# Attention over 64 pairs of heads: a pair's projection, rotation and first scores in other places of four engines' programs

**Profile.** One profiled execution on the slowest core, in us unless ns is written; L12 is line 12 of the kernel. 1 busy time (PEld: TensorE's weight loads), 2 busy tenths in 40 slices (PEclk: granted clock), 3 DMA queues, 4 the chain that ended last, 5 costly groups with the idle time before them and its releaser, 6 DMA issues. The chain is left out here.

```text
span 1897.8 us, 30011 instructions
## 1 busy us (share of the span) xinstructions
PE 1453.4 (77%) x9624; PEld 1086.2 (57%) x9624; DVE 1270.5 (67%) x2666; ACT 1059.4 (56%) x2657; POOL 681.2 (36%) x688
## 2 busy tenths in 40 slices
PE   3699638965997136946999999999999999985790
PEld 3599613444997126934555555555555555555790
DVE  5665357656653665543888888888888888884551
ACT  5366425443665343643666666666666676664460
POOL 0386377002873744361122222222222222220526
PEclk8699858976999557956999999999999999995795
DMA  6122411010222223210000000000000000001223
GB/s 205 34 70 72 148 38 37 1 48 21 70 73 51 69 57 101 64 49 3 1 1 1 1 1 1 1 1 1 1 1 1 1 1 1 1 1 45 56 57 90
DMA packets 75497, 70.02 MB, mean 37 GB/s; under 512 B 12320, under 2 KB 67632, under 8 KB 75088
## 3 DMA queue, kind: packets, MB, share of 16 engines
q1 hardware_dynamic: 62032, 40.82, 7.0%
q0 software_dynamic: 13312, 27.29, 6.3%
HBM read 42.89 MB, written 25.17 MB: 36 GB/s over the span
## 5 line engine op out<-in xcount | busy, mean ns | idle before, releaser
L626 POOL DMA_INDIRECT m_xg<-xn_rows,m_row_of x224 | 253.0, 1129 | 378.3 <-POOLq L461 274.5
L670 ACT ACTIVATE m_hid<-m_h_ps,m_wb 128x128 f32<-128x128 f32 x896 | 255.7, 369 | 133.7 <-PE m_h_ps L696 133.2
L644 DVE COPY m_wb<-l_experts 128x1156 f32 x224 | 188.1, 842 | 166.3 <-DVE m_ys L656 154.6
L696 PE MATMUL m_h_ps<-m_xg_t,m_wb 128*128 128x128 f32 x1792 | 243.8, 280 | 1.8 <-ACT m_xg_t L664 1.0
L704 PE MATMUL m_y_ps<-m_wb,m_hid 128*128 128x128 f32 x1792 | 238.4, 276 | 1.4 <-ACT m_hid L670 1.4
L696 PEld LDWEIGHTS m_h_ps<-m_xg_t,m_wb 128*128 128x128 f32 x1792 | 224.2, 197 | 3.8 <-issue 2.6
L704 PEld LDWEIGHTS m_y_ps<-m_wb,m_hid 128*128 128x128 f32 x1792 | 219.5, 193 | 2.1 <-ACT m_hid L670 2.1
L1478 DVE SCALAR_TENSOR_TENSOR pa_a<-pa_s_ps,pa_decay 128x1024 f32<-128x1024 f32 (+1 forms) x192 | 193.9, 1037 | 8.2 <-PE pa_s_ps L1696 8.2
L1574 ACT ACTIVATE pa_a<-pa_a 128x1024 f32<-128x1024 f32 (+1 forms) x192 | 168.6, 909 | 45.3 <-DVE pa_a L1478 38.0
L1696 PE MATMUL pa_s_ps<-pa_q_t,pa_k_t 64*128 64x512 f32 (+3 forms) x1024 | 178.9, 466 | 1.9 <-ACT pa_k_t L1607 1.3
L1552 POOL TENSOR_TENSOR pa_y_rstd<-pa_sq_sum,pa_head_eps 128x8 f32<-128x8 f32 x64 | 13.5, 211 | 446.8 <-DVE pa_sq_sum L1518 446.8
(11 more groups left out here) (272 smaller groups left out, 2800.5 us busy)
## 6 DMA issues: line engine op xcount, KB each, us to landing
y_slots<-m_ys SPq DMA_DIRECT2D x224, 64.0 KB, 1.5
l_experts<-in_l_experts_dram SPq DMA_DIRECT2D x2, 4624.0 KB, 15.3
xn_rows<-m_nm_xn SPq DMA_DIRECT2D x24, 256.0 KB, 2.3
m_xg<-xn_rows,m_row_of POOLq DMA_INDIRECT x224
stream<-in_x_dram SPq DMA_DIRECT2D x8, 256.0 KB, 5.4
m_yl<-y_slots,m_slot_of POOLq DMA_INDIRECT x128, 2.5
xn_rows<-m_cm_xn SPq DMA_DIRECT2D x8, 256.0 KB, 2.2
out_dram<-stream SPq DMA_DIRECT2D x8, 256.0 KB, 2.4
```

The costliest lines, as they stand in the source:

```text
L626: pool.indirect_dma_start(xg[j % R][:, :], None, net.xn_rows, bass.IndirectOffsetOnAxis(ap=row_of[:, j:j + 1], axis=0)).then_inc(gathered[ ...
L644: c["w_ready"].by(dve.tensor_copy(wb[j % W_RING][:, :], flat(experts.weights[:, bass.ds(e, 1), :])))
L670: last = act.activation(hid[j % 2][:, k, :], h_ps[j % 2][:, k, :], ACT.Gelu, bias=wb[j % W_RING][:, B1_AT + k:B1_AT + k + 1])
L696: last = pe.matmul(h_ps[j % 2][:, k, :], wb[j % W_RING][:, k * P:(k + 1) * P], xg_t[j % 2][:, :], start=True, stop=True, skip_group_check= ...
```

**Old kernel.**

| what | before |
|---|---|
| time, median of 3 runs | 1901.0 us (1896.96 to 1901.1) |
| time of the profiled execution | 1899.54 us |
| its span | 1897.8 us |
| TensorE matmul busy | 1453.4 us (77%) |
| VectorE busy | 1270.5 us (67%) |
| ScalarE busy | 1059.4 us (56%) |
| GpSimd busy | 681.2 us (36%) |
| mean granted TensorE clock | 0.867 |

**Computes.**

```python
q, k = rope(q), rope(k)                    # v unrotated; k, v shared by RATIO = 2 query heads
s = einsum('bthd,bshd->bhts', q, k) * scale
logits = 2 * log(abs(s) + 1e-30) + log_G[..., :, None] - log_G[..., None, :]
m = max(where(mask, logits, -inf), -1)
a = where(mask, exp(logits - m), 0)
num = einsum('bhts,bshd->bthd', a, v)
y = num / (sum(a, -1) + 1e-6)
y = (y - mean(y)) / sqrt(var(y) + 1e-9) * ln_w
out = y.reshape(B, T, -1) @ w_proj
```

**Modification.** TensorE's program now has, in step h: scores y of h, turned values of h - 1, scores z of h, turned output of h - 2, turned queries and keys of h + 1, scores x of h + 1, projection of h + 2, the first block of the values, the turned maxima, and the rest of the values. VectorE rotates pair h + 2 in two pieces, with the addition later; the first maximum and the others stand apart, with the output group's addition between them. ScalarE's order follows, and GpSimd's last multiplication no longer waits for the next pair's maxima.

```diff
+VALUE_PART = {0: "x", 1: "y", 3: "y", 2: "z"}
 # VectorE
-                rope(0)
-                weigh(0, "x")
-                for h in range(heads):
-                    weigh(h, "y")
-                    weigh(h, "z")
-                    if group_at(h) is not None:
-                        add_group(group_at(h))
-                    if h >= 1:
+                for h in range(-2, heads + 3):
+                    if there(h):
+                        weigh(h, "y")
+                        weigh(h, "z")
+                        first_largest(h)
+                    if group(h - 3):
+                        add_group(h - 3)
+                    if there(h):
+                        largest(h)
+                    if there(h - 1):
                         sum_squares(h - 1)
-                    if h + 1 < heads:
-                        rope(h + 1)
-                    largest(h)
-                    read_top(h)
-                    if h + 1 < heads:
+                    if there(h + 2):
+                        rope(h + 2)
+                    if there(h):
+                        read_top(h)
+                    if there(h + 1):
                         weigh(h + 1, "x")
-                    divide(h)
-                sum_squares(heads - 1)
-                add_group(heads - OUT_GROUP)
+                    if there(h + 2):
+                        add_qk(h + 2)
+                    if there(h):
+                        divide(h)
 # GpSimd, normalise
-                    c["topped"].wait(pool, min(h + 2, heads))
 # ScalarE
-                for h in range(heads):
-                    square(h, "x")
-                    if h >= 1:
-                        square_y(h - 1)
-                    square(h, "y")
-                    square(h, "z")
-                    if h + 1 < heads:
-                        decay_off(h + 1)
-                        keep_v(h + 1)
-                    keep_o(h)
-                    if h + 1 < heads:
-                        decay_diagonal(h + 1)
-                        keep_qk(h + 1)
-                    if h >= 1:
-                        keep_y(h - 1)
+                for h in range(-2, heads + 3):
+                    if there(h):
+                        decay_diagonal(h)
+                    if there(h - 1):
+                        keep_o(h - 1)
+                    if there(h):
+                        square(h, "x")
+                    if there(h + 1):
+                        keep_v(h + 1)
+                    if there(h - 2):
+                        keep_y(h - 2)
+                    if there(h + 1):
+                        keep_qk(h + 1)
+                    if there(h):
+                        square(h, "y")
+                        square(h, "z")
+                    if there(h - 1):
                         square_y(h - 1)
+                    if there(h + 1):
+                        decay_off(h + 1)
 # TensorE
-                for h in range(heads):
-                    score(h, "y")
-                    score(h, "z")
-                    if group_at(h) is not None:
-                        output_group(group_at(h), h)
-                    if h + 1 < heads:
-                        project(h + 1)
-                        spread(h + 1)
-                    value(h)
-                    if h + 1 < heads:
-                        mask(h + 1)
-                    turn_o(h)
-                    if h + 1 < heads:
-                        turn_qk(h + 1)
-                    turn_top(h)
-                    if h + 1 < heads:
-                        score(h + 1, "x")
-                    if h >= 1:
-                        turn_y(h - 1)
+                for h in range(-2, heads + 3):
+                    if there(h):
+                        score(h, "y")
+                    if there(h - 1):
+                        turn_o(h - 1)
+                    if there(h):
+                        score(h, "z")
+                    if there(h - 2):
+                        turn_y(h - 2)
+                    if there(h + 1):
+                        turn_qk(h + 1)
+                    if group(h - 3):
+                        output_group(h - 3, h)
+                    if there(h + 1):
+                        spread(h + 1)
+                        score(h + 1, "x")
+                    if there(h + 2):
+                        project(h + 2)
+                    if there(h):
+                        value(h, (0,))
+                        turn_top(h)
+                    if there(h + 1):
+                        mask(h + 1)
+                    if there(h):
+                        value(h, (1, 3, 2))
```

More of the change, by code:

```diff
@@ L1408, in groups_before, with there, group @@
         return max(h - 1, 0) // OUT_GROUP
-    def group_at(h):
-        first = h - 1 - OUT_GROUP
-        return first if first >= 0 and first % OUT_GROUP == 0 else None
+    def there(h):
+        return 0 <= h < heads
+    def group(h):
+        return there(h) and h % OUT_GROUP == 0
     with ExitStack() as ctx:
@@ L1465, in rope, with add_qk @@
                                                       pairs(rope_s[:, :, :]), ALU.mult))
+                def add_qk(h):
                     c["rope_ab"].wait(dve, h + 1)
@@ L1481, in weigh, with first_largest @@
                         op0=ALU.add, op1=ALU.mult))
+                def first_largest(h):
+                    c["top_turned"].wait(dve, h)
+                    c["squared_y"].wait(dve, h + 1)
+                    c["topped_step"].by(dve.tensor_tensor(top[:, :, P:], a[:, :, P:S], a[:, :, block_at(1, 1):block_at(1, 1) + 3 * P],
+                                                          ALU.max))
                 def largest(h):
                     block_row = lambda i: a[:, :, block_at(i, i):block_at(i, i) + (TB - i) * P]
-                    c["top_turned"].wait(dve, h)
-                    c["squared_y"].wait(dve, h + 1)
-                    c["topped_step"].by(dve.tensor_tensor(top[:, :, P:], a[:, :, P:S], block_row(1), ALU.max))
                     c["squared_z"].wait(dve, h + 1)
@@ L1623, in keep_y @@
                     c["y_copied"].by(act.activation(y_t[h % 4][:, :], g_ps[:, :], ACT.Copy))
[L1625 to L1628, removed]
-                for h in range(heads):
-                    square(h, "x")
-                    if h >= 1:
+                for h in range(-2, heads + 3):
[15 more added lines that the diff above has]
+                    if there(h - 1):
                         square_y(h - 1)
-                    square(h, "y")
-                    square(h, "z")
-                    if h + 1 < heads:
+                    if there(h + 1):
                         decay_off(h + 1)
-                        keep_v(h + 1)
-                    keep_o(h)
-                    if h + 1 < heads:
-                        decay_diagonal(h + 1)
-                        keep_qk(h + 1)
-                    if h >= 1:
-                        keep_y(h - 1)
-                square_y(heads - 1)
-                keep_y(heads - 1)
             @block.tensor
@@ L1698, in score, with value @@
                     c[f"scored_{part}"].by(last)
[L1700 to L1705, removed]
+                def value(h, parts):
+                    if 0 in parts:
+                        c["v_ready"].wait(pe, h + 1)
+                        c["y_raw"].wait(pe, h)
+                        c["added"].wait(pe, groups_before(h))
+                    for i in parts:
+                        part = VALUE_PART[i]
                         c[f"squared_{part}"].wait(pe, h + 1)
@@ L1711, in value @@
                                              skip_group_check=True)
-                    c["valued"].by(last)
+                    if 2 in parts:
+                        c["valued"].by(last)
                 def turn_top(h):
@@ L1740, in output_group @@
                     c["y_copied"].wait(pe, first + OUT_GROUP)
-                    c["y_raw"].wait(pe, h)
+                    c["y_raw"].wait(pe, min(h, heads))
                     for k in range(OUT_GROUP):
@@ L1747, in output_group @@
                     c["group_ready"].by(last)
[L1749 to L1753, removed]
-                for h in range(heads):
-                    score(h, "y")
-                    score(h, "z")
-                    if group_at(h) is not None:
-                        output_group(group_at(h), h)
-                    if h + 1 < heads:
-                        project(h + 1)
-                        spread(h + 1)
-                    value(h)
-                    if h + 1 < heads:
-                        mask(h + 1)
-                    turn_o(h)
-                    if h + 1 < heads:
-                        turn_qk(h + 1)
-                    turn_top(h)
-                    if h + 1 < heads:
-                        score(h + 1, "x")
-                    if h >= 1:
-                        turn_y(h - 1)
-                turn_y(heads - 1)
-                output_group(heads - OUT_GROUP, heads)
```

(8 more changed lines are left out.)

**Forecast.** The prediction took a loop through three engines as the bound: VectorE's work 10.7 + wait 1.3 + handovers 0.3 = 12.3 us a pair, against 12.60. The 0.3 us less over 64 pairs is 19 us, giving 1882 us, range 1856 to 1904.

**Outcome.** About level: a run takes 0.23% less time than it did.

| what | before | after |
|---|---|---|
| time, median of 12 runs each | 1899.87 us (1896.96 to 1901.1) | 1895.37 us (1892.26 to 1897.7) |
| ratio | 1 | 0.9977, 95% interval 0.9968 to 0.9985 |
| span of the profiled execution | 1897.8 us | 1893.7 us |
| step without / with an output group | 11.75 / 13.45 us | 12.30 / 12.55 us |
| mean step of the even part | 12.60 us | 12.42 us |

The kernel became faster by 4.5 us, 0.23%; a gain of 19 us, from 1901.0 to 1882, had been forecast. The steps are the distances from one read of the turned maxima on VectorE to the next. The two kinds of step have almost become equal: the one with an output group became 0.90 us shorter, the one without 0.55 us longer.

What follows compares the result with a forecast made beforehand.

Steps and rivals of the forecast that it cites:

- a loop through the key copies: Attention pair: TensorE's blocks, ScalarE's copies and squares, VectorE's maxima and read set the period, 12.3 us a pair.
- the three waits would be covered: TensorE's waits for copied values, maxima and raw output, 1.05 us a pair, get other work put in front.
- the loop takes 12.3 us, "0.3 us less over 64 pairs",: Attention period per pair falls from 12.60 to 12.3 us, 19 us over 64 pairs.
- the four terms given for it: After the read: TensorE's blocks 3.6 us, query copy a half, key copies 1.18, squares 1.0; put at 6.1 with handovers.
- the sum: Loop per pair: VectorE's work 10.7 us, its wait before the first maximum 1.3, handovers 0.3, together 12.3 us.
- TensorE's 11.6 us "lies below" the loop: TensorE's work per attention pair, 11.6 us, is less than the 12.3 us loop, so it does not set the period.
- "the longer start and end" are even: Start and end of the attention pipeline become longer but were taken as even, with no time charged.
- The strongest way to the other side: Key copy ahead of ScalarE's second squares delays maxima half a us: loop 12.75 us, total 1911 us; chance of slower 0.18.

Runs made afterwards that it cites:

- the first fill: Changed kernel plus unread matmuls in TensorE's waits of the first three steps, six before the first turned queries: 1891.41 us, ratio 0.9966 to the kernel before.

**Why the prediction was right in direction and wrong in size.**

The forecast was 1882 us, 19 us faster; 4.5 us came. The main cause has two parts of about the same size. In the even part of the attention a mean step became 0.18 us shorter instead of 0.3, so that the last sixty steps gained 11.0 us instead of 18: the step without an output group follows a loop through the key copies, 12.30 us long, and the step with one is filled by TensorE's own work, busy 12.54 of 12.54 us. And the longer start, for much of it at half of TensorE's clock, together with the end gave back 8.2 us.

**That the three waits would be covered** held. TensorE's idle time for the copied values, the maxima and the raw output fell from 57.6 us (over some 55 pairs) to 2.0.

**That a loop through the key copies would remain** held in kind. VectorE's standstill moved from the read of the turned maxima (66.5 us) to the first maximum (80.2 us), and it waits there 80.2 / 57 = 1.41 us a step, against 1.3 forecast. With one of the two key copies left out, 0.58 us of ScalarE's time a step, the kernel took 1883.97 us, 11 us less; with one copy more it took 1923.57 us, 28 us more.

**That the loop takes 12.3 us, "0.3 us less over 64 pairs",** was mis-sized: a mean step takes 12.42 us, 0.18 us less. The term that was too small is the stretch from the read of the turned maxima, through TensorE's blocks, the key copies and the squares, to VectorE's first maximum. It stood at 6.1 us, though the four terms given for it (3.6, 0.5, 1.18 and 1.0) add up to 6.28; with 6.28 the same sum gives a loop of 12.48 us and a time of about 1893 us. Measured from the end of the read, it is 6.64 us in a step without an output group (1304.90 to 1311.54 us) and 6.48 in one with it (1317.20 to 1323.68), a mean of 6.56. That the loop came out only 0.12 us too short is partly luck: from the first maximum to the end of the read it took 5.86 us, where the sum had 6.2. In VectorE's terms: it waits 1.41 us for the squares, another 16.2 / 57 = 0.28 us for the values in front of the weighing, which the sum did not have, and works 10.57 us instead of 10.7; the rest, 0.16 us, are small gaps.

**That TensorE's 11.6 us "lies below" the loop** is the step that failed outright. The 11.6 us are the mean of two unlike steps: in the kernel before, TensorE was busy 10.56 us in a step without an output group and 12.54 us in one with it, which is already more than 12.3. After the change it is busy 10.95 of 12.30 us and 12.54 of 12.54 us. In the step with a group the loop ends at the same moment, as the next scores y start 0.14 us behind the read there and 0.15 us in the other step; but shortening the loop does not help. With one key copy left out the step with a group took 12.63 us, all of them TensorE's; the step without fell by 0.34 us only, as a second loop (values, weighing, scores x) stood right behind the first.

Per mean step, over 250 us of the even part, TensorE's busy time is 229.44 / 250 x 12.60 = 11.56 us before and 236.43 / 250 x 12.42 = 11.75 us after; its idle time is 1.04 and 0.67 us. So idle time fell by 0.37 us and 0.19 us of that came back as busy time, all of it in the step without a group, which goes with the blocks that are now cut in two. For the values this is shown: they take 2.50 us in two pieces and 2.30 in one, and with one piece the busy time of a mean step fell to 11.68 us. For the scores the traces point the same way (1.71 us in two pieces, 1.53 in one, each to the start of the next block), but no run puts them together again. Putting the values together again is no way out: it took 1904.43 us, since the turned maxima and the next scores y then come later.

**That "the longer start and end" are even** failed too, and costs as much again: 8.2 us. Up to the first read of the turned maxima the changed kernel takes 4.69 us longer, in the next three steps 1.87, behind the last read 1.60. At the start TensorE waits 3.00 us for the first rotated queries and keys, 0.85 us for the first copied keys and 1.64 us for the first weighing, and its granted clock stands at half (1.2 of 2.4 GHz) for much of the time up to 928 us: the second projection takes 3.78 us, the third 2.97, against 1.99 at the full clock. With spare matmuls in these waits of the first three steps alone the granted clock read 1.00 from 888 to 928 us, the stretch up to the fourth read took 59.64 instead of 66.42 us, and the kernel 1889.82 us. This agrees with the Trainium skill, page "TensorE: Matmul & The Clock Gate", section "Part 1: The HAM clock gate", which says that "the default state is throttled, and activity releases the throttle". The 1.60 us at the end were not tested, nor was the wait that GpSimd lost by itself.

**The strongest way to the other side**, that the key copies delay the maxima by another half us and a step takes 12.75 us, did not come: a mean step takes 12.42 us. The step without a group did become 0.55 us longer than before, to 12.30 us; leaving out one of its two key copies took back 0.34 us of that.

**What to carry to other kernels.**

Idle time of 8% on the busiest engine is not 8% to be had. Where steps differ, take the engine's work for each kind: a mean of 11.6 us hid a step of 12.54. Then count how much of the wait moves to the next edge of the dependence graph, and measure that edge by adding one more of its instructions and by leaving one out, as was done with the key copies. Cutting blocks in two to cover waits had a price on the very engine that is short of time, here 0.19 us of busy time a step against 0.37 us of idle time saved. A longer pipeline has a start and an end, and here the start, with its waits on TensorE, was paid in part at half the clock; look at the clock by short stretches there before calling it even.

**What the runs showed of the hardware.**

The granted clock of the changed kernel fell around the first two waits of 1.17 us for the keys and not around the later ones of the same length. Ahead of the first, which ended at 910.29 us, TensorE had waited 1.64 and 0.56 us since 904.9; the scores behind it took 1.79 us and the next projection 2.97. Ahead of the second, which ended at 924.01 us, it had waited 0.56 us; there they took 1.86 and 2.91 us. Ahead of the one that ended at 937.74 us it had not waited in that step, and from there on the scores behind each of these waits, every second step, took 1.13 us, the projection 1.99, and the granted clock read 1.00. So a wait has to be read with the others around it.

The six spare matmuls of identity times 512 columns ran 5.31 us with the granted clock at 1.00, 0.89 us each in f32, each shown as two instructions; that is why the first fill was too long for a wait of 3 us.
